# Graph attention layers: VectorE operands moved to PSUM, one linear bank, other order of three transfers

**Profile.** One profiled execution on the slowest core, in us unless ns is written; L12 is line 12 of the kernel. 1 busy time (PEld: TensorE's weight loads), 2 busy tenths in 40 slices (PEclk: granted clock), 3 DMA queues, 4 the chain that ended last, 5 costly groups with the idle time before them and its releaser, 6 DMA issues.

```text
span 1949.2 us, 22240 instructions
## 1 busy us (share of the span) xinstructions
PE 762.6 (39%) x5773; PEld 489.8 (25%) x5773; DVE 1031.5 (53%) x2519; ACT 611.2 (31%) x1780; POOL 1259.3 (65%) x1019
## 2 busy tenths in 40 slices
PE   0044545554588888884274435571000000000000
PEld 0033434443244444432153324451000000000000
DVE  0356767775666666663236648672275665920000
ACT  0144555555366666653152324341000000000000
POOL 1047888888167763232678888704788888677776
PEclk9976566665799999997677677786555555555555
DMA  3887777776478886652884457558443626300000
GB/s 92 324 286 143 154 162 151 157 160 141 125 245 270 281 252 216 220 177 92 285 241 111 91 103 123 137 100 191 114 130 100 178 56 192 141 32 19 17 18 15
DMA packets 302149, 294.57 MB, mean 151 GB/s; under 512 B 186586, under 2 KB 227876, under 8 KB 300412
## 3 DMA queue, kind: packets, MB, share of 16 engines
q1 hardware_dynamic: 207394, 151.78, 28.1%
q10 hardware_dynamic: 41242, 104.35, 15.1%
q0 software_dynamic: 53440, 37.62, 12.8%
HBM read 143.98 MB, written 151.82 MB: 152 GB/s over the span
## 4 chain that ended last, share of the span: by engine, by line
POOL 32%; issue 9%; DMA 4%; DVE 4%; PE 2%; POOLq 0%; ACT 0%; SPq 0%; DVEq 0%; ACTq 0%
POOL F_layers L1260 12%; POOL F_layers L1278 10%; POOL out_dram L1289 10%; DMA out_dram<-oout_layers 2%; DMA dh_layers<-node_table 1%; DVE F_layers L1510 1%; PE ps_h_layers L1327 1%; PE ps_t_layers L1337 1%; PE ps_n_layers L1315 0%; DMA lead_layers<-merged_rows,leadat_all 0%; DMA merged_rows<-F_layers 0%; POOLq L1289 0%; DVE oout_layers L1542 0%; DVE F_layers L1524 0%; DVE F_layers L1528 0%
## 5 line engine op out<-in xcount | busy, mean ns | idle before, releaser
L846 POOL DMA_INDIRECT agg_tables<-tot_agg,idx_agg x196 | 314.0, 1602 | 159.1 <-DVE idx_agg L663 89.7
L1041 POOL DMA_INDIRECT ring_mlp<-node_table,dtile_dense x196 | 198.7, 1014 | 232.8 <-issue 186.6
L1278 POOL DMA_INDIRECT F_layers<-node_table,idx_layers x196 | 266.9, 1362 | 74.9 <-issue 59.4
L1260 POOL DMA_INDIRECT F_layers<-node_table,src_all x196 | 267.8, 1367 | 59.7 <-issue 59.7
L1289 POOL DMA_INDIRECT out_dram<-S_layers,rowidx_all x196 | 198.6, 1013 | 72.4 <-issue 62.1
L1066 PE MATMUL ps_h_mlp<-hxT_mlp,w_dense 128*128 128x512 f32 x392 | 193.1, 616 | 4.3 <-ACT hid_mlp L935 4.3
L1410 ACT ACTIVATE sc_layers<-sc_layers 128x96 f32<-128x96 f32 (+2 forms) x10 | 2.7, 268 | 480.0 <-DVE sc_layers L1498 480.0
L761 PE MATMUL ps_n_agg<-lo_agg,hi_agg 128*128 128x392 bf16 x196 | 67.1, 492 | 210.4 <-DVE lo_agg L706 210.4
L1345 PE MATMUL ps_m_layers<-ident_all,m_layers 128*128 128x128 f32 x4 | 1.2, 388 | 355.2 <-DVE m_layers L1493 355.2
L1327 PE MATMUL ps_h_layers<-gT_layers,gw1blk_all 128*128 128x512 f32 (+1 forms) x150 | 89.8, 684 | 119.9 <-ACT hT_layers L1389 119.5
L935 ACT ACTIVATE hid_mlp<-ps_h_mlp,hbias_dense 128x512 f32<-128x512 f32 x196 | 124.6, 681 | 35.2 <-PE ps_h_mlp L1066 29.1
(11 more groups left out here) (264 smaller groups left out, 1871.5 us busy)
## 6 DMA issues: line engine op xcount, KB each, us to landing
agg_tables<-zero_early ACTq DMA_DIRECT2D x48, 544.0 KB, 6.9
node_table<-zero_early SPq DMA_DIRECT2D x48, 528.0 KB
node_table<-row_mlp ACTq DMA_DIRECT2D x48, 528.0 KB
ag_mlp<-agg_tables ACTq DMA_DIRECT2D x48, 512.0 KB, 4.9
dh_layers<-node_table SPq DMA_DIRECT2D x96, 256.0 KB, 4.7
own_rows<-ring_mlp SPq DMA_DIRECT2D x49, 264.0 KB, 5.1
node_table<-lin_layers SPq DMA_DIRECT2D x48, 264.0 KB, 2.9
lin_layers<-node_table SPq DMA_DIRECT2D x48, 264.0 KB, 3.6
```

What stands on the lines that cost most here:

```text
L846: nc.gpsimd.indirect_dma_start(out=W["sums"], out_offset=bass.IndirectOffsetOnAxis(ap=idx[:, b, i:i + 1], axis=0), in_=tot[:, b, i], in_of ...
L1041: nc.gpsimd.indirect_dma_start(out=ring[:, slot, i, :], out_offset=None, in_=W["tab1"], in_offset=bass.IndirectOffsetOnAxis(ap=con["dtile" ...
L1260: nc.gpsimd.indirect_dma_start(out=F[:, c, :], out_offset=None, in_=halves, in_offset=bass.IndirectOffsetOnAxis(ap=con["src2"][:, c:c + 1] ...
L1278: nc.gpsimd.indirect_dma_start(out=F[:, c, :], out_offset=None, in_=W["tab2"], in_offset=bass.IndirectOffsetOnAxis(ap=idx2[:, c:c + 1], ax ...
```

**Starting point.**

| what | value |
|---|---|
| median of 3 runs | 1944.94 us (1930.02 to 1954.55) |
| profiled execution | 1951.27 us, span 1949.2 us |
| busy: GpSimd (POOL), VectorE (DVE), TensorE (PE), ScalarE (ACT) | 1259.3, 1031.5, 762.6, 611.2 us |
| layer 1's first gather starts at | 1340.33 us |
| layer 0: part 4 merged at, its rows' store issued at | 1309.4, 1318.08 us |
| first scatter comes after | about 1686 us |

**Task.**

```python
def _gat_layer(x, src, dst, n_nodes, W, a_src, a_dst, b):
    h = x @ W
    alpha_s = h @ a_src
    alpha_d = h @ a_dst
    e = jax.nn.leaky_relu(alpha_s[src] + alpha_d[dst], NEG_SLOPE)
    m = jax.ops.segment_max(e, dst, num_segments=n_nodes)
    w = jnp.exp(e - m[dst])
    z = jax.ops.segment_sum(w, dst, num_segments=n_nodes)
    alpha = w / (z[dst] + 1e-16)
    out = jax.ops.segment_sum(alpha[:, None] * h[src], dst, num_segments=n_nodes)
    return out + b
...
h = _gat_layer(x, src, dst, n_nodes, W1, a_src1, a_dst1, b1)
h = jax.nn.relu(h)
out = _gat_layer(h, src, dst, n_nodes, W2, a_src2, a_dst2, b2)
return out
...
h = jnp.maximum(_layernorm(x, axis=-1), 0.0)
x = x + _L1_gnn_ref(h, edge_index, L1_gnn_W1, ...)
```

**Change tried.** Small operands of VectorE's wide operations are copied into or written to a PSUM bank `ps_v`: the attention vectors `arow`, the bias `gb2`, the edge power, the decay of the scans and the two shares. The product of `S` with its share goes to PSUM (`ps_p`) in pieces of 8 columns and is added to `F` from there; before, `S` was overwritten in one operation. The linear matmul has one PSUM tile `ps_t` instead of two, so it waits for ScalarE's copy of the unit before. SyncE issues the load of target rows of parts 1 to 4 among the node units instead of all ahead of them, and issues the store of the last part's merged rows before the stores of part 3's edge rows.

```diff
--- before.py
+++ after.py
@@ -1137,8 +1137,12 @@
         hT = tmp.sb("hT", [P, 2, CH // 2])
         ps_n = [tmp.ps(f"ps_n{k}", [P, 4, P]) for k in range(2)]
         ps_h = tmp.ps("ps_h", [P, 512])
-        ps_t = [tmp.ps(f"ps_t{k}", [P, 4, 256]) for k in range(2)]
+        ps_t = tmp.ps("ps_t", [P, 4, 256])
         ps_m = tmp.ps("ps_m", [P, 512])
+        ps_v = tmp.ps("ps_v", [P, 512])
+        ps_p = tmp.ps("ps_p", [P, UNIT, D])
+        arow, gb2 = ps_v[:, 0:2 * D].rearrange("p (k f) -> p k f", k=2), ps_v[:, 2 * D:3 * D]
+        scale = ps_v[:, 3 * D:3 * D + 4 * PW].rearrange("p (k w) -> p k w", k=4)
         sem = tmp.sem
         near_in, lead_in, lead_own_in = con["near_in"], con["lead_in"], con["lead_own_in"]
         rows_out, leads_out = con["rows_out"], con["leads_out"]
@@ -1204,12 +1208,22 @@
                 parts, view = node_view(W["tab1"], i, WIDE)
                 sp.dma_start(dh[0:parts, i % NH], view[:, :, 0:D]).then_inc(node_in[i % NH], 16)
 
+            def load_own(k):
+                cols = slice(STARTS[k], STARTS[k + 1])
+                sp.dma_start(S[:, cols, :], own_view[:, cols, :]).then_inc(own_in[k], 16)
+
+            def save_merged(k):
+                cols = slice(STARTS[k], STARTS[k + 1])
+                sp.wait_ge(merged, k + 1)
+                sp.dma_start(merged_view[:, cols, :], F[:, cols, :]).then_inc(merged_saved, 16)
+
             for i in range(NH):
                 load(i)
-            for k in range(NP):
-                cols = slice(STARTS[k], STARTS[k + 1])
-                sp.dma_start(S[:, cols, :], own_view[:, cols, :]).then_inc(own_in[k], 16)
+            load_own(0)
+            own_at = {("node", sum(shares_of[:k]) - 8): k for k in range(1, NP)}
             for u in number:
+                if u in own_at:
+                    load_own(own_at[u])
                 if u[0] == "node":
                     if u[1] + NH < CHUNKS:
                         load(u[1] + NH)
@@ -1218,10 +1232,10 @@
                     sp.dma_start(view, lin[0:parts, u[1] % NO]).then_inc(table_saved[u[1] % NO], 16)
                 elif u[0] == "edge":
                     k = part_of(u)
-                    if u[1] == STARTS[k]:
-                        cols = slice(STARTS[k], STARTS[k + 1])
-                        sp.wait_ge(merged, k + 1)
-                        sp.dma_start(merged_view[:, cols, :], F[:, cols, :]).then_inc(merged_saved, 16)
+                    if u[1] == STARTS[k] and k < NP - 1:
+                        save_merged(k)
+                    if u[1] == STARTS[NP - 2]:
+                        save_merged(NP - 1)
                     sp.wait_ge(lin_out, number[u] + 1)
                     cols = slice(u[1], u[1] + 2 * pairs_of(u))
                     sp.dma_start(edge_rows[:, cols, :], S[:, cols, 0:ROW]).then_inc(edge_saved, 16)
@@ -1331,10 +1345,9 @@
                 i = number[u]
                 n = pairs_of(u)
                 pe.wait_ge(hid_out, i + 1)
-                if i >= 2:
-                    pe.wait_ge(lin_out, i - 1)
+                wait(pe, lin_out, i)
                 for a in range(n):
-                    mm = nc.tensor.matmul(ps_t[i % 2][:, a, 0:2 * ROW], hT[:, i % 2, a * P:a * P + P], con["bd2"][:],
+                    mm = nc.tensor.matmul(ps_t[:, a, 0:2 * ROW], hT[:, i % 2, a * P:a * P + P], con["bd2"][:],
                                           start=True, stop=True)
                 mm.then_inc(lin_done, 1)
 
@@ -1399,10 +1412,10 @@
                 elif u[0] == "edge":
                     out = S[:, u[1]:u[1] + 2 * n, 0:ROW]
                 else:
-                    nc.scalar.copy(lead2[:], ps_t[i % 2][:, 0, 0:ROW]).then_inc(lin_out, 1)
+                    nc.scalar.copy(lead2[:], ps_t[:, 0, 0:ROW]).then_inc(lin_out, 1)
                     return
                 nc.scalar.copy(out.rearrange("p (a v) c -> p a v c", v=2),
-                               ps_t[i % 2][:, 0:n, 0:2 * ROW].rearrange("p a (v c) -> p a v c", v=2)).then_inc(lin_out, 1)
+                               ps_t[:, 0:n, 0:2 * ROW].rearrange("p a (v c) -> p a v c", v=2)).then_inc(lin_out, 1)
 
             def weights(layer, k):
                 w = PARTS[k]
@@ -1455,7 +1468,7 @@
                 for a, b in pieces[k]:
                     w = b - a
                     link(nc.vector.tensor_tensor(prod[:, 0:w, 0:D], rows[:, a:b, 0:D],
-                                                 con["arow"][:, which:which + 1].to_broadcast([P, w, D]), ALU.mult))
+                                                 arow[:, which:which + 1].to_broadcast([P, w, D]), ALU.mult))
                     link(nc.vector.tensor_reduce(sc[:, i, a - STARTS[k]:b - STARTS[k]], prod[:, 0:w, 0:D], AX.X, ALU.add))
 
             def leaky(out, v):
@@ -1467,6 +1480,7 @@
                 cols = slice(c0, c1)
                 step = layer * NP + k
                 v = [sc[:, i, 0:w] for i in range(14)]
+                power, decay, share, share_own = (scale[:, i, 0:w] for i in range(4))
                 mk, mprev = m[:, c0 + 1:c1 + 1], m[:, c0:c1]
                 if layer == 0:
                     dve.wait_ge(own_in[k], 16)
@@ -1501,13 +1515,14 @@
                 link(nc.vector.tensor_tensor(v[8], mk, v[6], ALU.subtract))
                 nc.vector.tensor_tensor(v[9], v[13], v[6], ALU.subtract).then_inc(shares, 1)
                 dve.wait_ge(powers, step + 1)
-                link(nc.vector.tensor_tensor(v[5], v[5], con["same"][:, cols], ALU.mult))
+                nc.vector.tensor_tensor(decay, v[5], con["same"][:, cols], ALU.mult)
+                link(nc.vector.tensor_copy(power, v[4]))
                 link(nc.vector.tensor_tensor(F[:, cols, 0:D], F[:, cols, 0:D],
-                                             v[4].unsqueeze(2).to_broadcast([P, w, D]), ALU.mult))
+                                             power.unsqueeze(2).to_broadcast([P, w, D]), ALU.mult))
                 link(nc.vector.tensor_copy(F[:, cols, D], v[4]))
 
                 for f in range(D + 1):
-                    ins = nc.vector.tensor_tensor_scan(F[:, cols, f], v[5], F[:, cols, f],
+                    ins = nc.vector.tensor_tensor_scan(F[:, cols, f], decay, F[:, cols, f],
                                                        last[:, f:f + 1] if k else 0.0, ALU.mult, ALU.add)
                 ins.then_inc(summed, 1)
                 dve.wait_ge(summed, step + 1)
@@ -1517,20 +1532,25 @@
                 link(nc.vector.tensor_tensor(v[12], v[10], F[:, cols, D], ALU.mult))
                 link(nc.vector.scalar_tensor_tensor(out=v[12], in0=v[12], scalar=1e-16, in1=v[11], op0=ALU.add, op1=ALU.add))
                 link(nc.vector.reciprocal(v[7], v[12]))
-                link(nc.vector.tensor_tensor(v[10], v[10], v[7], ALU.mult))
-                link(nc.vector.tensor_tensor(v[11], v[11], v[7], ALU.mult))
+                nc.vector.tensor_tensor(share, v[10], v[7], ALU.mult)
+                link(nc.vector.tensor_tensor(share_own, v[11], v[7], ALU.mult))
                 link(nc.vector.tensor_copy(F[:, cols, D], v[12]))
                 link(nc.vector.tensor_copy(F[:, cols, D + 1], v[6]))
                 link(nc.vector.tensor_tensor(F[:, cols, 0:D], F[:, cols, 0:D],
-                                             v[10].unsqueeze(2).to_broadcast([P, w, D]), ALU.mult))
-                link(nc.vector.tensor_tensor(S[:, cols, 0:D], S[:, cols, 0:D],
-                                             v[11].unsqueeze(2).to_broadcast([P, w, D]), ALU.mult))
-                nc.vector.tensor_tensor(F[:, cols, 0:D], F[:, cols, 0:D], S[:, cols, 0:D], ALU.add).then_inc(merged, 1)
+                                             share.unsqueeze(2).to_broadcast([P, w, D]), ALU.mult))
+                for c in range(c0, c1, UNIT):
+                    e = min(c + UNIT, c1)
+                    link(nc.vector.tensor_tensor(ps_p[:, 0:e - c], S[:, c:e, 0:D],
+                                                 share_own[:, c - c0:e - c0].unsqueeze(2).to_broadcast([P, e - c, D]), ALU.mult))
+                    ins = nc.vector.tensor_tensor(F[:, c:e, 0:D], F[:, c:e, 0:D], ps_p[:, 0:e - c], ALU.add)
+                    if e < c1:
+                        link(ins)
+                ins.then_inc(merged, 1)
                 if layer == 1:
                     dve.wait_ge(merged, step + 1)
                     link(nc.vector.tensor_tensor(S[:, cols, 0:D], F[:, cols, 0:D], S[:, cols, HALF:HALF + D], ALU.add))
                     nc.vector.tensor_tensor(S[:, cols, 0:D], S[:, cols, 0:D],
-                                            con["gb2row"][:].unsqueeze(1).to_broadcast([P, w, D]), ALU.add).then_inc(result[0], 1)
+                                            gb2.unsqueeze(1).to_broadcast([P, w, D]), ALU.add).then_inc(result[0], 1)
 
             def out_rows(nodes):
 
@@ -1541,7 +1561,7 @@
                     wait(dve, out_saved[o], 16 * (i // NO))
```

(4 more changed lines are left out.)

**Effect.** Faster: a run takes 4.5% less time than it did.

The kernel went from 1943.93 us to 1854.8 us (medians): ratio 0.9545, 95% interval 0.9505 to 0.9584. The profiled spans are 1949.2 and 1853.3 us. The forecast of 1830 us was 25 us too low, and its range of 1785 to 1885 us holds the time.

The account below looks back on a forecast made before the run. The prediction took GpSimd, held in its gathers by VectorE's two-operand SBUF reads, to bound the changed part. It summed 1945 - 68 - 45 - 5 = 1827, said 1830 us, and expected between 1785 and 1885 us.

Parts of the forecast that it names:

- middle case: Both layers: with the change only halfway effective, the scans alone would keep holding GpSimd; near 1885 us, no chance given.
- GpSimd seems held while VectorE reads two operands from SBUF: Attention layers' gathers: one meeting 65 scans took 12.96 us, against 0.94 us when VectorE is quiet.
- 73 us of holding in each layer: Both layers' gathers: about 0.37 us over a scatter's time, for 196 gathers, was counted as GpSimd being held.
- The other operand and the result still use SBUF, so nothing is freed: VectorE's changed operations: holding stays, some 10 us of work is added, about 1950 us; no chance of its own given.
- Layer one gains 68 us: First attention layer: gathers end about 73 us earlier, merged rows leave earlier, node loads pack more densely; 68 us counted.
- loss by denser loads: First attention layer: node loads packed more densely take back some of the gain; no separate size given.
- The last merged rows leave some 5 us earlier: End of the first attention layer: the last merged rows were to leave some 5 us earlier.
- Layer two gains 45 us: Second attention layer: gathers shrink by 73 us, but scatters wait for node rows paced by VectorE; 45 us counted.
- The scatters give 5 us: Second attention layer's scatters: held only by the last parts, they were to give 5 us.
- The single bank costs nothing visible: Linear matmul's single PSUM bank: no visible cost, as ScalarE's copy ends during TensorE's next transposes.
- Split products and extra copies add some 10 us of VectorE work: VectorE's work in the case that PSUM operands free nothing: some 10 us added, kernel at about 1950 us.

**Why the prediction was right, and where its sizes were off.**

Layers one and two of the prediction are layers 0 and 1 of the kernel; layer 1's first gather is the first one of layer two. Line numbers are those of the changed kernel.

**Main cause.** VectorE operations that read two operands from SBUF held GpSimd's indirect DMAs. Before, a gather that met 65 scans of 14.2 us took 13.0 us instead of 0.94 us, and gathers averaged 1.36 us. With one operand in PSUM they average 0.94 and 1.02 us. With these operands moved and the transfers left as they had been, the kernel took 1851.7 us, ratio 0.956 (0.952 to 0.961); with the transfers changed and the operands left in SBUF, 1924.5 us, ratio 0.994 (0.991 to 0.997). With the scans' operand alone put back into SBUF it took 1868.1 us, and a gather was held for 12.6 us again. That is the mechanism that the prediction named, and the measured 1854.8 us (from 1943.9 us, ratio 0.9545) lies in its range, 25 us above its 1830 us. Its middle case, that the scans alone keep holding, was put near 1885 us; the kernel with the scans' operand back took 1868.1 us.

The Trainium skill, "SBUF — State Buffer", section "Who interferes with whom", says that a VectorE instruction with two SBUF inputs contends with a GpSimd instruction that reads SBUF, and one with at most one SBUF input, outside the 2-port perf modes, does not. By that rule the trace agrees: after the change an addition of 3.36 us with both inputs in SBUF held a gather for 3.82 us, and the equally long one after it, with a PSUM input, let one pass in 0.94 us.

**"GpSimd seems held while VectorE reads two operands from SBUF": right, but not for every scan.** Before, three blocks of 48 columns in layer 0 held a gather for 10.4 to 13.0 us, but the block of 32 columns, with the same operands in SBUF, let gathers pass in 0.94 to 1.02 us. The forecast of 73 us of holding in each layer came from 0.37 us a gather. Its own rows give 0.35 us against the mean scatter and 0.42 us against the undisturbed gather, so 68 or 83 us; measured were 83 us in layer 0 and 67 us in layer 1. That the 73 us lie between them is in part luck.

**"The other operand and the result still use SBUF, so nothing is freed": no.** This was the strongest way to the other side. Gathers of 0.94 us ran all through blocks whose scans read one operand and write their result in SBUF.

**"Layer one gains 68 us": 63.1 us.** From the start of the layers to layer two's first gather it is 339.1 us instead of 402.2 us. The gathers gave more than forecast: from the first to the end of the last 244.4 us instead of 327.3 us. But 20 us of that were lost between the last gather of layer one and the first of layer two, 92.8 us instead of 73.0 us. There the node units set the pace: of the chain of waits from 1150 to 1226 us, about 60% is TensorE's work on units, about a third are node loads, and none is GpSimd's. TensorE waited 98.2 us for node loads instead of 77.5 us:

```profile
L1333 PE MATMUL ps_n_layers<-ident_all,dh_layers 128*128 128x128 f32 x196 | 35.4, 311 | 98.2 <-DMA dh_layers<-node_table 98.2
```

The forecast had counted some loss by denser loads. They are only a part of it: with the operands moved and the transfers left as they had been, this wait was 83.8 us, and still 15.6 us of the gathers' gain were lost. ScalarE computes the weights of the last part only behind all node units, and VectorE waited 7.4 us for them, but so it did before.

**"The last merged rows leave some 5 us earlier": true, but lost again in the changed kernel.** The lead row, which needs them, was computed 8 us sooner after the merge, and its store then landed in 8.7 us instead of 1.6 us. So the merge to layer two's first gather took 30.1 us, against 30.9 us before. In four other kernels with the early store the lead row's store landed in 1.8 to 2.4 us, and the same stretch took 23.9 to 24.7 us. Why the store was slow in the changed kernel's profile is not shown. With that order alone put back the kernel took 1852.9 us, ratio 0.957 (0.953 to 0.961), not clearly apart from 0.9545; a gain of some 5 us would lie within this noise.

**"Layer two gains 45 us": 31.6 us, the step that was mis-sized.** Its gathers shrank by 66.8 us, but 35 us of it came back as a wait ahead of the first scatter (45.5 us instead of 10.4 us). The prediction named the right limiter, VectorE's plain rows and merges, and gave it too little. Chain of waits after, the starts of the first wide product of parts 0, 1 and 2:

```profile
1347.82 3.37 DVE F_layers L1520
...
1417.46 3.37 DVE F_layers L1520
...
1491.56 3.37 DVE F_layers L1520
```

A round of one merge and 12 chunks of rows takes VectorE 70 to 74 us, where 48 gathers at 1.25 us need 60 us. In the two rounds VectorE is busy for 53.0 and 56.9 us, waits 15.0 and 15.6 us for stores of output rows, and never waits for a gather. Before, the rounds took 84.7 and 87.7 us with store waits of the same size (14.7 and 15.6 us) and, on top, waits for gathers of 16.5 and 14.7 us. So the change took out the waits for gathers, and VectorE's work and its store waits were left. The chunk of 106 partitions adds to it: its load and its store took 14.8 and 15.0 us one after the other, where chunks of 128 partitions took 4.8 and 4.2 us (medians). With that chunk taken first, the wait fell from 45.5 to 35.3 us; with three output buffers instead of two it fell to 39.9 us and the waits moved from stores to loads. The stretch from first gather to first scatter shrank by 10.9 and 9.0 us with these, to 294.2 and 296.1 us, where three kernels with the row loop unchanged took 305.1, 306.1 and 308.1 us. So the row loop's trips through memory are a part of it by one profile each, though neither whole kernel is clearly apart from the changed one by its ratio (0.952 and 0.945, against 0.9545); that the rest is VectorE's own order of work is read from the trace and was not tried.

**"The scatters give 5 us": 6.3 us.** They had been held only by the last parts' wide operations, as forecast: their busy time fell from 198.6 to 192.3 us.

**"The single bank costs nothing visible": right as far as the trace shows; no run put the second bank back alone.** With the single bank, the changed transfers and the operands in SBUF the kernel took 0.994 of the time before. TensorE's wait for ScalarE's copy ahead of the linear matmuls is 0.8 us in sum from 1030 us on:

```profile
L1350 PE MATMUL ps_t_layers<-bd_all,hT_layers 128*128 128x132 f32 x438 | 63.3, 290 | 1.4 <-ACT S_layers L1417 0.8 <-ACT hT_layers L1402 0.5
```

**"Split products and extra copies add some 10 us of VectorE work": 4 us net.** VectorE's busy time went from 1031.5 to 1035.5 us, with the scans 4.6 us shorter (98.9 us instead of 103.5 us).

The profiled execution also began its layers 5.1 us later than the one before, in stages that the change does not touch.

**What to carry to other kernels.**

Where GpSimd issues many indirect DMAs, look at what VectorE does while one of them is long: if it reads two operands from SBUF, moving the smaller one to PSUM frees GpSimd; here it cost VectorE 4 us of 1031.5 us. Then size the gain by the engine that takes over: compute the period of the next slowest loop (here 70 to 74 us against 60 us) before adding up the stalls. A transfer that is moved ahead in an in-order queue holds back what it passes, so ask which of those the next stage waits for. Here seven edge stores were held back, and the next stage still began 7 to 8 us sooner after the merge in four of five profiles. The changed kernel's own profile, read alone, hides this behind one slow store.

**What the runs showed of the hardware that was not expected.**

- A held gather can wait through many short operations, 13.0 us over 65 scans of about 0.22 us, and yet in another block of 65 scans with the same operands gathers took 0.95 to 1.09 us, and in two blocks of 32 columns 0.94 to 1.02 us. The trace does not show what decides it; up to 12 us hang on each block.
- Repeated runs scatter more where scans read two operands from SBUF: between the lowest and the highest run lie 8.8 to 25.9 us in four series of 4 to 13 runs before, 23.5 us in 10 runs with the transfers alone changed and 12.4 us in 4 runs with the scans' operand alone put back, but 2.7 us in 4 runs of the changed kernel and 3.1 to 6.6 us in 4 runs each of the four others with these operands in PSUM. That would fit blocks of scans which hold GpSimd in one run and not in the next; it was not tested.
- At the end of layer 1 a transfer of 212 KB over 106 partitions took 14.8 to 15.6 us, where one of 256 KB over 128 partitions took 4.2 to 4.8 us in the median; as the last node load of layer 0 the 212 KB took 9.8 to 10.4 us. The Trainium skill, "DMA: Bandwidth & Descriptors", section "Why a DMA increments its semaphore by 16 and not by 1", states that the number of DMA engines is the largest up to 16 that divides the slowest dimension of both sides. By that rule 106 partitions would get 2 engines, as an estimate; the longer time agrees in direction, and the number of engines was not read from a trace.
